# Routed experts of three batches on sorted blocks of tokens in an attention and mixture-of-experts kernel

### Which function is being tuned?

```python
x = x + xattn(layernorm(x), ctx)          # x (4, 512, 128), ctx (4, 154, 128), 16 heads of 8, keys masked
flat = layernorm(x).reshape(2048, 128)
probs = softmax(flat @ router_w + router_b)              # 8 experts
topk_probs, topk_idx = top_k(probs, 2)
weights = zeros_like(probs).at[arange(T)[:, None], topk_idx].add(topk_probs)
shared_out = gelu(flat @ sw1 + sb1) @ sw2 + sb2          # hidden size 256
h1 = gelu(einsum('td,edh->teh', flat, rw1) + rb1)
expert_out = einsum('teh,ehd->ted', h1, rw2) + rb2
x = x + shared_out + einsum('ted,te->td', expert_out, weights)
```

### What does the change do?

Batches 0 to 2 no longer go through all routed experts. After the router, `place` counts the tokens of each expert (a matmul with a triangle of ones gives each token its number within its expert), pads each expert to blocks of 128 rows, and gives each token two rows in an array in device memory. GpSimd scatters the normed rows there by indirect DMAs (`scatter`), the sync engine reads them back transposed (`sorted`), and four blocks at a time form a "quad". A quad's expert numbers are read into TensorE's registers and choose the weights. Its result is stored (`send`), gathered back by token (`collect`) and added with the gates (`combine`). Batches 0 and 1 are sorted together (six quads), batch 2 alone (four quads). The shared expert of all batches and all of batch 3 stay dense: 12 dense items and 10 quads, unrolled. In the setup, GpSimd's zeroing of the key and value tiles waits for the masks, more constants are made, and the value bias is added by VectorE when it takes the values out of PSUM; a matmul with a row of ones added it before. The split of the weights stands earlier in the table, and buffers share memory.

```diff
+    SORTED = ((0, 1), (2,))
+    DENSE = 3
+    TILES = tuple(len(batches) * T for batches in SORTED)
+    BLOCKS = tuple(-(-(2 * 128 * tiles + E * 127) // 512) * 4 for tiles in TILES)
+    QUADS = tuple(blocks // 4 for blocks in BLOCKS)
+    AT_TILE = {b: (k, n * T) for k, batches in enumerate(SORTED) for n, b in enumerate(batches)}
+    ITEMS = [("dense", 0, b) for b in range(DENSE)]
+    ITEMS += [("quad", k, q) for k in range(len(SORTED)) for q in range(QUADS[k])]
+    ITEMS += [("dense", pos, DENSE) for pos in range(NE)]
+    EARLY = 3
+    RING = 4
+    dense_number = [sum(item[0] == "dense" for item in ITEMS[:n]) for n in range(len(ITEMS))]
+    LAST_QUAD = [max(n for n, item in enumerate(ITEMS) if item[:2] == ("quad", k)) for k in range(len(SORTED))]
...
+    for n in range(EARLY, len(ITEMS)):
+        ONCE["up", 0, n] = 81.3 + 1.3 * (n - EARLY)
+        ONCE["down", 0, n] = 81.3 + 1.3 * (n - EARLY) + 3.2
...
-    LOW_W_AT, LOW_W_GAP = 65.76, 0.04
+    LOW_W_AT, LOW_W_GAP = 44, 0.04
...
+        setup = sb("setup", [128, 3840])
+        maskmat = setup[:, 0:1024].rearrange("p (h b k) -> p h b k", h=2, b=B)
+        ctxA = setup[:, 1024:1536].rearrange("p (b d) -> p b d", b=B)
+        ctxB = setup[0:KR, 1536:2048].rearrange("p (b d) -> p b d", b=B)
+        ctxT4 = setup[:, 2048:2560].rearrange("p (b g k) -> p b g k", b=B, g=G)
+        ctxT = setup[:, 2560:3200].rearrange("p (b k) -> p b k", b=B)
+        maskrows = setup[:, 3200:3840].rearrange("p (b k) -> p b k", b=B)
...
+        xhl = setup[:, 0:DENSE * T * D].bitcast(f16).rearrange("p (t a d) -> p t a d", a=2, d=D)
...
+        homes = [setup[:, 1536 + 512 * n:2048 + 512 * n] for n in range(4)] + [wkS[:, :, :, :].rearrange("p s g r -> p (s g r)"), extra[:, :]]
+        homes += [w1[:, 2 * n:2 * n + 2, :].rearrange("p e h -> p (e h)") for n in range(4)]
+        fS = [[homes[sum(QUADS[:k]) + q].bitcast(f16).rearrange("p (a n) -> p a n", a=2) for q in range(QUADS[k])] for k in range(len(SORTED))]
+        gy = kd[:, :, :, :, :].rearrange("p b s g k -> p (b s g k)").bitcast(f32)[:, 0:DENSE * 2 * T * D].rearrange(
...
+        xg = [nc.dram_tensor(f"xg{k}", [BLOCKS[k] * 128, 2 * D], f16, kind="Internal").ap() for k in range(len(SORTED))]
+        yg = [nc.dram_tensor(f"yg{k}", [BLOCKS[k] * 128, D], f32, kind="Internal").ap() for k in range(len(SORTED))]
...
+                if name == "sorted":
+                    sp.wait_ge(scattered[b], 16 * 2 * TILES[b])
+                    for q in range(QUADS[b]):
+                        sp.dma_start_transpose(fS[b][q], xg[b][512 * q:512 * (q + 1), :]).then_inc(quad_loaded[b][q], 16)
+                    continue
+                if name == "send":
+                    _, k, q = ITEMS[s]
+                    sp.wait_ge(down_free, s + 1)
+                    sp.dma_start(yg[k][512 * q:512 * (q + 1), :].rearrange("(j p) d -> p j d", p=128),
+                                 pr[:, sum(QUADS[:k]) + q, :].rearrange("p (j d) -> p j d", d=D)).then_inc(y_stored[k], 16)
...
+                elif n == 2:
+                    sp.wait_ge(route_consts, 1)
+                    for k in range(len(SORTED)):
+                        sp.dma_start(xg[k].rearrange("(j p) d -> p j d", p=128),
+                                     zeros16[:, :].unsqueeze(1).broadcast_to([128, BLOCKS[k], 2 * D])).then_inc(cleared, 16)
...
+            for n, b in enumerate(range(DENSE)):
+                sp.wait_ge(combined, n + 1)
+                sp.dma_start(out_v[:, b * T:(b + 1) * T, :], xb[:, b * T:(b + 1) * T, :]).then_inc(stored, 16)
+            sp.wait_ge(down_free, len(ITEMS))
+            sp.dma_start(out_v[:, DENSE * T:B * T, :], xb[:, DENSE * T:B * T, :]).then_inc(stored, 16)
...
+                    if b < DENSE:
+                        pool.wait_ge(xn2_ready, b + 1)
+                        after(pool.tensor_copy(xhl[:, b * T:(b + 1) * T, 0, :], xn2[:, :, :]))
+                        pool.tensor_tensor(xhl[:, b * T:(b + 1) * T, 1, :], xn2[:, :, :], xhl[:, b * T:(b + 1) * T, 0, :],
+                                           ALU.subtract).then_inc(xhl_ready, 1)
...
+                elif name == "scatter":
+                    pool.wait_ge(slots_ready, b + 1)
+                    pool.wait_ge(xhl_ready, SORTED[b][-1] + 1)
+                    pool.wait_ge(cleared, 16 * len(SORTED))
+                    for t in range(TILES[b]):
+                        for r in range(2):
+                            pool.indirect_dma_start(
+                                out=xg[b], out_offset=bass.IndirectOffsetOnAxis(ap=slot[b][:, r, t:t + 1], axis=0),
+                                in_=xhl[:, SORTED[b][0] * T + t, :, :].rearrange("p a d -> p (a d)"),
+                                in_offset=None).then_inc(scattered[b], 16)
+                elif name == "collect":
+                    k, t0 = AT_TILE[b]
+                    pool.wait_ge(y_stored[k], 16 * QUADS[k])
+                    for r in range(2):
+                        for t in range(T):
+                            pool.indirect_dma_start(
+                                out=gy[:, b, r, t, :], out_offset=None, in_=yg[k],
+                                in_offset=bass.IndirectOffsetOnAxis(ap=slot[k][:, r, t0 + t:t0 + t + 1], axis=0)).then_inc(collected[b], 16)
...
+                    pool.wait_ge(masks_ready, 1)
                     pool.memset(kdr[:, 2:4, :, :, :].bitcast(f32), 0.0)
                     pool.memset(kd[:, 2:4, :, :, :].bitcast(f32), 0.0).then_inc(keys_zeroed, 1)
                     pool.memset(va[:, :, :, :], 0.0)
...
+            def gelu(n):
+                kind, pos, g = ITEMS[n]
+                if n == 0:
+                    act.wait_ge(w_lo_ready, 2 * NE)
+                if kind == "quad":
+                    act.wait_ge(biases_ready, pos + 1)
                 for c in range(C):
                     act.wait_ge(up_full, n * C + c + 1)
+                    if c == 0 and n >= 2:
                         act.wait_ge(hl_ready, n - 1)
+                    if kind == "dense":
+                        last = nc.scalar.activation(h32[:, n % 2, c, :], banks[:, up_bank(n, c), :], ACT.Gelu, scale=1.0 / WSCALE,
+                                                    bias=b1c[:, pos * C + c:pos * C + c + 1])
+                    else:
+                        for j in range(4):
+                            at = slice(128 * j, 128 * (j + 1))
+                            last = nc.scalar.activation(h32[:, n % 2, c, at], banks[:, up_bank(n, c), at], ACT.Gelu, scale=1.0 / WSCALE,
+                                                        bias=biasS[pos][:, 4 * g + j, c:c + 1])
+                    last.then_inc(gelu_done, 1)
+                if kind == "dense":
+                    act.wait_ge(gelu_done, n * C + C)
+                    if n >= RING:
+                        act.wait_ge(down_full, n - RING + 1)
+                    nc.scalar.activation(hh[:, n % RING, :, :], h32[:, n % 2, :, :], ACT.Copy).then_inc(hh_ready, 1)
...
+            def low_parts(n):
                 dve.wait_ge(gelu_done, n * C + C)
+                if ITEMS[n][0] == "quad":
+                    if n >= RING:
+                        dve.wait_ge(down_full, n - RING + 1)
+                    after(nc.vector.tensor_copy(hh[:, n % RING, :, :], h32[:, n % 2, :, :]))
+                else:
+                    dve.wait_ge(hh_ready, dense_number[n] + 1)
+                nc.vector.tensor_tensor(hl[:, n % RING, :, :], h32[:, n % 2, :, :], hh[:, n % RING, :, :], ALU.subtract).then_inc(hl_ready, 1)
+            def take_down(n):
+                kind, pos, g = ITEMS[n]
+                dve.wait_ge(down_full, n + 1)
+                if kind == "quad":
+                    dve.wait_ge(oT_ready, B * SL)
+                    nc.vector.tensor_scalar(pr[:, sum(QUADS[:pos]) + g, :], banks[:, down_bank(n), :], 1.0 / WSCALE, None, ALU.mult).then_inc(down_free, 1)
+                    return
+                if pos == 0:
                     dve.wait_ge(acc_ready, g + 1)
+                else:
+                    dve.wait_ge(down_free, n)
                 for t in range(T):
+                    at = g * T + t
+                    last = nc.vector.scalar_tensor_tensor(xb[:, at, :], banks[:, down_bank(n), t * D:(t + 1) * D],
+                                                          gate64[:, at, pos:pos + 1], xb[:, at, :], ALU.mult, ALU.add)
                 last.then_inc(down_free, 1)
...
+                elif name == "valuesA":
+                    dve.wait_ge(values_padded, 1)
+                    dve.wait_ge(spread_ready, 1)
+                    nc.vector.tensor_tensor(va[:, :, :, 0:DH], shared(step).rearrange("p (b h d) -> p b h d", b=B, d=DH),
+                                            bvB[:, :].rearrange("p (h d) -> p h d", d=DH).unsqueeze(1).broadcast_to([KA, B, H, DH]),
+                                            ALU.add).then_inc(values_ready, 1)
...
+                elif name == "place":
```

(207 more changed lines are left out.)

183 lines of the change are left out of this document (70 added, 113 removed).

### What does the profiler show before the change?

One profiled execution on the slowest core, in us unless ns is written; L12 is line 12 of the kernel. 1 busy time (PEld: TensorE's weight loads), 2 busy tenths in 40 slices (PEclk: granted clock), 3 DMA queues, 4 the chain that ended last, 5 costly groups with the idle time before them and its releaser, 6 DMA issues.

```text
span 302.2 us, 5746 instructions
## 1 busy us (share of the span) xinstructions
PE 245.1 (81%) x1814; PEld 143.0 (47%) x1814; DVE 225.0 (74%) x634; ACT 185.7 (61%) x295; POOL 54.3 (18%) x89
## 2 busy tenths in 40 slices
PE   2086988897769777887598868968799999999993
PEld 1042653433235332453244434455567777777772
DVE  7959328989998488666958565158768888888885
ACT  2122123454454698665254785677979989898980
POOL 5900006700040403012950060001000000000000
PEclk9997557999999999999779999999999999999999
DMA  7000000820000000000000000000000000000004
GB/s 196 11 0 1 1 10 2 252 62 1 4 1 1 3 0 2 3 2 0 2 1 2 1 3 0 3 0 2 0 3 2 0 0 0 0 0 0 0 0 139
DMA packets 7988, 5.36 MB, mean 18 GB/s; under 512 B 796, under 2 KB 7457, under 8 KB 7969
## 3 DMA queue, kind: packets, MB, share of 16 engines
q1 hardware_dynamic: 7665, 4.99, 5.7%
q10 hardware_dynamic: 304, 0.13, 0.2%
HBM read 4.01 MB, written 1.05 MB: 17 GB/s over the span
## 4 chain that ended last, share of the span: by engine, by line
PE 53%; DVE 25%; ACT 11%; issue 9%; POOL 1%; DVEq 0%; ACTq 0%; POOLq 0%
PE banks L930 5%; PE banks L833 5%; PE banks L798 4%; PE banks L834 4%; PE banks L835 4%; DVE mx L703 4%; PE banks L810 4%; PE banks L812 4%; PE banks L811 4%; PE banks L914 3%; PE banks L900 3%; PE banks L892 3%; DVE maskcol L623 2%; PE banks L881 2%; DVE qs L697 2%
## 5 line engine op out<-in xcount | busy, mean ns | idle before, releaser
L703 DVE TENSOR_REDUCE mx<-banks 128x2 f32<-128x308 f32 x128 | 55.0, 473 | 21.3 <-PE banks L900 20.7
L592 DVE TENSOR_TENSOR hl<-h,hh 128x1024 f16<-128x1024 f32 x36 | 44.8, 1245 | 16.4 <-ACT hh L460 16.2
L525 ACT ACTIVATE pr<-banks 128x512 f32<-128x512 f32 x80 | 45.9, 591 | 15.1 <-PE banks L914 14.6
L833 PE MATMUL banks<-w2h,hh 128*128 (+1 forms) x288 | 50.2, 219 | 3.2 <-DVE xb L606 1.5
L834 PE MATMUL banks<-w2l,hh 128*128 (+1 forms) x288 | 50.1, 219 | 0.0
L835 PE MATMUL banks<-w2h,hl 128*128 (+1 forms) x288 | 50.1, 219 | 0.0
L900 PE MATMUL banks<-kd,qs 128*128 128x308 f16 x128 | 36.6, 314 | 11.8 <-DVE mx L703 8.7
L606 DVE SCALAR_TENSOR_TENSOR xb<-banks,gate,xb 128x128 f32<-128x128 f32 x144 | 40.2, 343 | 2.8 <-PE banks L835 2.7
L460 ACT ACTIVATE hh<-h 128x1024 f16<-128x1024 f32 x36 | 38.0, 1057 | 4.4 <-PE banks L835 1.9
L453 ACT ACTIVATE h<-banks,bcur 128x512 f32<-128x512 f32 x48 | 31.1, 685 | 3.8 <-PE banks L812 2.0
L833 PEld LDWEIGHTS banks<-w2h,hh 128*128 128x128 f16 x288 | 28.1, 98 | 9.5 <-issue 6.3
(11 more groups left out here) (162 smaller groups left out, 391.9 us busy)
## 6 DMA issues: line engine op xcount, KB each, us to landing
xs<-in_x SPq DMA_DIRECT2D x4, 256.0 KB, 3.8
w<-in_L_ffn_rw SPq DMA_DIRECT2D x1, 1024.0 KB, 5.4
out_x<-xb SPq DMA_DIRECT2D x4, 256.0 KB, 2.3
ctxA<-in_ctx SPq DMA_DIRECT2D x1, 256.0 KB
qs<-maxT SPq DMA_DIRECT2D x16, 4.0 KB
w<-in_L_ffn_sw SPq DMA_DIRECT2D x2, 128.0 KB, 6.3
wk<-in_L_xattn_Wk ACTq DMA_DIRECT2D x1, 64.0 KB, 3.4
wq<-in_L_xattn_Wq ACTq DMA_DIRECT2D x1, 64.0 KB, 3.6
```

The source lines that it names most:

```text
L525: act.activation(pr[:, k % PR, :], banks[:, SCOREB + k % 2, :], ACT.Exp, scale=SCALE).then_inc(exp_done, 1)
L592: nc.vector.tensor_tensor(hl[:, g, :, :], h32[:, n % 2 if isinstance(pos, int) else g % 2, :, :], hh[:, g, :, :], ALU.subtract).then_inc(h ...
L703: nc.vector.tensor_reduce(mx[:, s, 2 * c:2 * c + 2, t], banks[:, n % MAXBANKS, 0:2 * KEYS].rearrange("p (g k) -> p g k", k=KEYS), axis=AX. ...
L833: mm(to, hh[:, g, c, at], hi, start=c == 0, stop=False)
```

### What were the times without the change?

| | |
|---|---|
| time, median of 3 runs | 305.38 us (305.34 to 306.86) |
| profiled execution | 303.9 us, its span 302.2 us |
| busy: TensorE, VectorE, ScalarE, GpSimd | 245.1, 225.0, 185.7, 54.3 us |
| share of the chain that ended last: TensorE, VectorE, ScalarE, issue | 53%, 25%, 11%, 9% |
| bytes moved by DMA | 5.36 MB |

### What happened to the run time?

Change in run time: +1.0%.

| | before | after |
|---|---|---|
| time, median of 16 runs each | 305.09 us | 308.68 us |
| profiled span | 302.2 us | 307.4 us |
| busy: TensorE, VectorE, ScalarE, GpSimd | 245.1, 225.0, 185.7, 54.3 us | 226.8, 207.6, 151.8, 113.1 us |
| bytes moved by DMA | 5.36 MB | 16.47 MB |

The changed kernel takes 1.0104 times as long (95% interval 1.0079 to 1.013). TensorE, VectorE and ScalarE each do less work, and yet the end comes later: the question is where they wait.

A forecast was written before the change was run, and what follows sets the result against it. Behind attention TensorE was taken to set the time before the change; afterwards, from 195.4 us, items priced largely by VectorE's work took some 75 us plus a 6 us tail, near 276; with setup gains, 274 us, range 259 to 294.

The forecast's parts named there:

- a quad on TensorE for a dense tile: Behind attention: a quad streams as many columns as a tile; on TensorE alone 15 items fewer are about 40 us.
- 3 to 3.4 us by VectorE's work: Price of each of ten quads: VectorE's half-precision copy, subtraction and one eviction, about 3 us a quad.
- the slower outcome: The changed kernel takes longer than the kernel before; chance 0.12.
- a quad of 7 us on TensorE and about 312 us: Strongest way to a slower kernel: reading expert numbers and addressing through them makes quads this long, and the saving is gone.
- The copy that VectorE takes over: A quad's half-precision copy on VectorE, at most about 1.2 us by the subtraction's row.
- The stretch from the first quad to the end: From 195.4 us: ten quads, nine dense items, placement, routing of batch 3 and additions, some 75 us.
- the tail: The end of the kernel after quads, dense items and additions, about 6 us.
- the additions of the returned rows: 24 additions on VectorE at 0.34 us each, 8 us.
- The start: The remaining items behind attention were counted from 195.4 us, where the third of 36 tiles starts before the change.
- the setup's gain: Moving the mask column and the value-bias matmuls gives perhaps 5 us, part taken back by later stages or the moved zeroing.
- the third dense item: One of 3 early items among the 22, leaving 19 where 34 stood.
- The other unknowns: Unpriced indirect DMAs and transposes: batches 0 and 1 have tens of microseconds, batch 2 hides behind six quads.

### Why was the prediction wrong?

The prediction was 274 us, 259 to 294, and faster with a chance of 0.85; measured were 308.7 us against 305.1, slower by 1.0%.

The main cause is the reading of the expert numbers into TensorE's registers: 40 reads, one for each block of 128 rows. With the numbers written into the program, and nothing else changed, the kernel took 280.7 us, so the reads cost 28 us, 0.70 us each; with two reads in place of 40 it took 280.4 us, with the weights still addressed through registers. The reads' own records add up to some 19 us (0.47 us each), and in the chain each read of the first quad leaves about 0.4 us without a matmul. TensorE's granted clock in the quads was 0.75 against 0.90 without the reads. The runs take the holes and the lower clock away together; the share of the clock alone wasn't measured.

The forecast took a quad on TensorE for a dense tile, by its columns, and priced it at 3 to 3.4 us by VectorE's work. Without the reads a quad took 3.2 us, with them 6.1 us. The prediction said that nothing in its rows prices the reads, and then left them out of the sum, at zero, and gave the slower outcome 12%. Its sentence on the other side, a quad of 7 us on TensorE and about 312 us, names what happened. The step that failed is that: an item that isn't priced, 40 times in order on TensorE, was taken for free rather than for a bounded risk. Its term in the sum was 0 and measured 28 us.

The agreement of the 3.2 us is in part luck. The copy that VectorE takes over was put at up to 1.2 us and took 0.69, so that VectorE's three operations are 2.6 us a quad; the rest of the 3.2 us goes by while batch 3's projection, norm and router, which the forecast counted apart, stand between the quads.

The stretch from the first quad to the end was put at 75 us for quads, dense items, placement, routing and additions, and 6 us for the tail. With the reads it was 103.3 us. Without them the first quad began at 201.0 us and the last addition ended at 275.7, the same 75 us, again in part by luck: the placements, which the forecast counted there, ran earlier, inside attention, and the gathers of the returned rows, which it didn't price, held GpSimd for 36.7 us of the stretch. In this run VectorE is the fullest engine of the last 36 us (29.2 us busy), as the prediction's rows had it; its groups from 238 to 278 us (times, count, busy, mean ns, idle before) are

```profile
L692 DVE TENSOR_TENSOR hl<-w,hh 128x1024 f16<-128x1024 f32 x10 | 12.1, 1211 | 0.0
L709 DVE SCALAR_TENSOR_TENSOR xb<-banks,gate,xb 128x128 f32<-128x128 f32 x36 | 10.0, 337 | 1.4 <-PE banks L1034 1.4
L930 DVE SCALAR_TENSOR_TENSOR xb<-kd,gateS,xb 128x128 f32<-128x128 f32 x24 | 6.8, 344 | 1.6 <-issue 1.5
```

These three are 29 us of work, the additions of the returned rows 6.8 us against the forecast 8.

The start was wrong too. The prediction let the stage begin at 195.4 us, less a part of the setup's gain. In the changed kernel it began at 201.5. The setup gained twice the forecast (put alone into the kernel before it brought 9.7 us, against 5), and attention lost 13.6 us again, by the trace to the placements and to the third dense item, which the prediction had counted as merely early.

Term by term, the forecast span was 195.4 + 75 + 6 = 276.4 us before the setup's gain, and the measured one 201.5 + 103.3 + 2.6 = 307.4 us: 6 us from the start, 28 us from the stretch with the reads, and 3 us back in the tail. In times of whole kernels: 305.0 - 9.7 (the setup put in alone) + 28 (the reads) - 14.6 (what is left for the rest of the change, 280.7 against 295.3) = 308.7 us.

The other unknowns were no cause. In the changed kernel the scatters and transposes of batches 0 and 1 were issued by 183 us, ahead of the first quad at 201.5, and those of batch 2 by 203, ahead of its quads, as forecast. The last gather was done on GpSimd at 292.9 us, and the last additions that use the gathered rows began at 301.5. With the reads gone this margin is used up: the 24 gathers ran in a row from 233.9 to 270.6 us, and VectorE stood idle for 1.5 us before the last additions, by the chain because of them. What a faster gather would give was not measured.

Two readings in the prediction are off, without weight for its sum. From 225 to 290 us the kernel before has records of 732 matmuls, which at 30 a tile are 24.4 tiles and 2.65 us each, not 26; and the mask column has 8 numbers a partition, not 4.

On the mask column the prediction was right: in the kernel before it ran 6.07 us beside GpSimd's zeroing, and 0.17 us once the zeroing waited for it. The Trainium skill, page "SBUF — State Buffer", section "SBUF: two separate sides", says that VectorE in its two-port modes and GpSimd share a pair of ports as a lock: the one that starts first has it for its whole instruction, and the other stands still. This trace agrees in that the column started at 7.60 us, just after the zeroing (7.46 us), and stood; but it ended at 13.67 us, when four of GpSimd's instructions had gone by and not one. In which mode VectorE ran the column, the trace doesn't say.

### What carries over to other kernels?

A value that the program had to read before it could address something was paid here on the engine that read it, in its queue's order and outside its busy time: count such reads like matmuls, and look for holes marked as issue. If nothing prices an item, multiply its count by the smallest and the largest cost that could hold and put that into the range. Moving reads to another stage gives a part of it: 24 of the 40 reads, moved into attention, gave 11 of the 17 us that their share of the cost was. When a change bundles parts, price each alone: here a small setup part was worth 9.7 us, and the large part ate it. And once the largest cost is gone, look for the next: without the reads, the row of 24 gathers on GpSimd, 36.7 us long, came close to setting the end.

### What did the runs show of the hardware?

- A read of one number from on-chip memory into TensorE's register took 0.30 us at the median (up to 0.60), 0.15 us for the arithmetic and 0.02 us for the range check, and a block that began with one was 0.89 us long in place of 0.32; what makes up the last 0.1 us of that, no row says. The Trainium skill, page "DMA: Bandwidth & Descriptors", section "Latency and other measured facts", gives a floor of about 600 ns for a `tensor_load`, without saying from which memory. The records here, all from on-chip memory, are half of that at the median, so the floor doesn't hold for them.
- An indirect DMA of 128 rows held GpSimd for 0.95 to 0.96 us at the median, with 0.30 us to the next (rows of 512 bytes, scattered or gathered); the longest, 1.97 us, started beside one of VectorE's subtractions, and others of 1.5 us and more beside subtractions and additions.
- Ten transposing DMAs of 256 KB each landed in 3.3 to 3.9 us, and one was issued about every 1.3 us; the first quads of both groups started behind them.
